# Depthwise circular convolution plus attention block: image rows and scaled filters by transfers, in place of transposed columns

### What does this kernel compute?

```python
# x: (32, 96, 56, 56) f32; gn = group norm over 32 groups of 3 channels
def _L0_conv_ref(x, weight, bias, meta_pe):      # weight (96, 1, 56, 1), meta_pe (1, 96, 56, 1)
    x = x + meta_pe
    x_cat = jnp.concatenate([x, x[:, :, :-1, :]], axis=2)
    out = jax.lax.conv_general_dilated(x_cat, weight, window_strides=(1, 1), padding='VALID',
                                       dimension_numbers=('NCHW', 'OIHW', 'NCHW'), feature_group_count=96)
    return out + bias[None, :, None, None]       # per channel: a circular convolution down each column
x = x + _L0_conv_ref(gn(x), ...)
x = x + _L1_conv_ref(gn(x), ...)                 # tokens: layer norm, MLP, linear attention, projection
```

### What does the change do?

Image 0 is loaded a second time with its rows on the partitions, and so are images 1 to 3, straight from the input. The norm is no longer applied ahead of the convolution. For image 0 a 57th row of the filter (offsets) times a row of ones adds what depends on mean and position, and the scale is applied when the result is added. For images 1 to 3, VectorE writes a scaled filter with the identity folded in (so the product already holds the residual), which is stored in HBM (scaled_d) and loaded back as circulant matrices; the convolved rows are stored in HBM (rows_d) and loaded into x1 with channels on the partitions. The position's own convolution is computed by VectorE once. There are 8 convolution parts for image 0 and 6 for each of the others, the latter all placed in the slots.

```diff
+KEEP_FIRST, KEEP_LAST, KEEP_LATE = 16, 6, 0
+KEEP = dict(mean=4, var=4, conv=2, back=1)
+def opening():
+    aggr, mean, var, offset = gn_steps("in", 0)
+    steps = kept([("pos", 0)] + stats("in", 0) + [aggr, ("pos", 1), mean, ("pos", 2), var, offset] + conv_parts(0))
+    setups = {1: 0, 2: 1, 3: 2, 4: 3, 5: 4}
+    for q, back in enumerate(quads("back", 0)):
+        steps += kept([back]) + ([("setup", setups[q])] if q in setups else [])
+        steps += [("stats", "mid", 0, q - 1)] * (q > 0)
+    aggr, mean, var, shift = gn_steps("mid", 0)
+    next_image = stats("in", 1)
+    steps += [("stats", "mid", 0, QUADS - 1), aggr] + next_image[:2] + kept([mean]) + next_image[2:4] + kept([var]) + next_image[4:]
+    aggr_1, mean_1, var_1, filter_1 = gn_steps("in", 1)
+    return steps + [shift, aggr_1] + kept([mean_1, var_1]) + [filter_1, ("keep", KEEP_LAST)]
+FILL_GAPS = (1, 3, 4, 7, 9, 11)
+PARTS = [
+    (conv_parts(1), 8),
+    (stats("in", 2), 18),
+    (gn_steps("in", 2), 25),
+    (stats("mid", 1), 26),
+    (gn_steps("mid", 1), 33),
+    (conv_parts(2), 40),
+    (stats("in", 3), 46),
+    (gn_steps("in", 3), 53),
+    (stats("mid", 2), 59),
+    (gn_steps("mid", 2), 66),
+    (conv_parts(3), 71),
+    (stats("mid", 3), 88),
+    (gn_steps("mid", 3), 95),
 ]
+            def image_rows(i):
+                for row, low, high in halves(i):
+                    sp.dma_start(xt[i][row:row + S, 0:high - low], rows_of(i, low, high)).then_inc(s_xt[i], 16)
+            def scaled_filter(i):
+                sp.wait_ge(s_scaled, i)
+                sp.dma_start(scaled_d[i - 1], scaled[:, i - 1, :]).then_inc(s_scaled_d[i], 16)
+                sp.wait_ge(s_scaled_d[i], 16)
+                sp.wait_ge(s_conv, part_count(i - 1, parts_of(i - 1) - 1))
+                for row, low, high in halves(i):
+                    first = scaled_d[i - 1].offset + low * G_COLS
+                    sp.dma_start(circ[row:row + S, 0:high - low],
+                                 bass.AP(scaled_d.tensor, first + 1, [[1, S], [G_COLS, high - low], [1, S]])).then_inc(s_circ[i], 16)
...
+            def to_channels(i):
+                sp.wait_ge(s_conv_out, part_count(i, parts_of(i) - 1))
+                for row, low, high in halves(i):
+                    sp.dma_start(rows_d[i - 1, :, low:high], xt[i][row:row + S, 0:high - low]).then_inc(s_rows_d[i], 16)
+                sp.wait_ge(s_rows_d[i], 32)
+                last_row = rows_d[i - 1].offset + (S - 1) * C * S
+                sp.dma_start(x1[:, i, :].rearrange("c (h w) -> c h w", w=S),
+                             bass.AP(rows_d.tensor, last_row, [[S, C], [-C * S, S], [1, S]])).then_inc(s_rows[i], 16)
+            for b, (start, end) in enumerate(BLOCKS):
+                for row, low, high in HALVES_0:
+                    if low + start < high:
+                        sp.dma_start(circ[row:row + S, start:end], circ_d[:, low + start:low + end]).then_inc(s_block[b], 16)
+                        sp.dma_start(xt[0][row:row + S, start:end], rows_of(0, low + start, low + end)).then_inc(s_block[b], 16)
+                if b == 0:
+                    ones(0)
             for dst, src in weights:
                 sp.dma_start(dst, src).then_inc(s_const, 16)
             sp.dma_start(x1[:, 1, :], x_d[1]).then_inc(s_load[1], 16)
+            sp.wait_ge(s_offset, 1)
+            for row, low, high in HALVES_0:
+                sp.dma_start(circ[row + S:row + S + 1, 0:high - low], offsets[low:high, :]).then_inc(s_circ[0], 16)
+            image_rows(1)
+            ones(1)
             sp.dma_start(x1[:, 2, :], x_d[2]).then_inc(s_load[2], 16)
...
+            scaled_filter(1)
+            image_rows(2)
+            ones(2)
+            sp.wait_ge(s_conv_pe, 1)
+            sp.dma_start(x1[:, 3, :], x_d[3]).then_inc(s_load[3], 16)
+            to_channels(1)
+            sp.wait_ge(s_back, quad_count(0, QUADS - 1))
+            image_rows(3)
+            ones(3)
+            for i in (2, 3):
+                scaled_filter(i)
+                to_channels(i)
...
                 pe.matmul(dst[0:C, 0:1], ident[0:C, 0:C], ident[0:C, 0:1], start=True, stop=True)
-                for k in range(n_ch):
-                    c = n_ch * p + k
-                    for r in COLUMNS:
-                        mm = pe.matmul(dst[r:r + S, N * k:N * k + N], circ[r:r + S, c, :], xt[r:r + S, c, w:w + N],
+                for j in range(CONV_CH):
+                    c = CONV_CH * p + j
+                    for row, _, _ in halves(i)[:2 if in_both(i, p) else 1]:
+                        mm = pe.matmul(dst[row:row + S, S * j:S * j + S], circ[row:row + FILTER_ROWS, c, :], xt[i][row:row + FILTER_ROWS, c, :],
                                        start=True, stop=True)
...
-                for k in range(CH):
-                    t = PAIR * SECOND * k
-                    mm = pe.transpose(dst[0:C, t:t + CTOK], xt[:, :, WP * i + CH * q + k], ident[0:CTOK, 0:CTOK])
+                (_, _, middle), (row, _, _) = HALVES_0
+                for k in range(CH * PAIR):
+                    w, to = CH * PAIR * q + k, slice(S * k, S * k + S)
+                    pe.transpose(dst[0:middle, to], rows_0[0:S, w, :], ident[0:S, 0:S])
+                    mm = pe.matmul(dst[middle:C, to], rows_0[row:row + S, w, 0:C - middle], ident[row:row + S, row:row + S], start=True, stop=True)
...
                 if norm == "mid":
-                    dve.wait_ge(s_back_out, quad_count(i, t))
-                    src = quad_rows(i, t)
+                    if i == 0:
+                        dve.wait_ge(s_back_out, quad_count(i, t))
+                    elif t == 0:
+                        dve.wait_ge(s_rows[i], 16)
+                    src = quad_rows(i, t) if i == 0 else x1[:, i, cols(t)]
...
+            def scale_filter(i):
+                filter_level(i)
+                dve.wait_ge(s_gn_a["in"], i + 1)
+                a = gn_a["in"][:, i, :]
+                dve.scalar_tensor_tensor(out=scaled[:, i - 1, 0:2 * S], in0=filt[:, R_TAPS:R_TAPS + 2 * S], scalar=a,
+                                         in1=filt[:, R_EYE:R_EYE + 2 * S], op0=ALU.mult, op1=ALU.add)
+                dve.wait_ge(s_gn_level, i + 2)
+                dve.scalar_tensor_tensor(out=scaled[:, i - 1, 2 * S:G_COLS], in0=gn_level[:, i, :].broadcast_to([C, S]), scalar=a,
+                                         in1=conv_pe[:], op0=ALU.mult, op1=ALU.add).then_inc(s_scaled, 1)
```

More of the change, by code:

```diff
@@ L58, with halves, parts_of, in_both @@
 HM = HIDDEN // 128
[L60 to L63, removed]
 SECOND = 64
 CTOK = SECOND + S
-COLUMNS = (0, SECOND)
+CONV_CH = 8
+HALVES_0 = ((0, 0, SECOND), (SECOND, SECOND, C))
+HALVES = ((0, 0, C // 2), (SECOND, C // 2, C))
+FILTER_ROWS = S + 1
+BLOCKS = [(0, 16), (16, 32), (32, 48), (48, 64)]
+R_TAPS, R_EYE, R_POS = 0, 2 * S, 4 * S
+R_COLS = R_POS + S
+G_COLS = 3 * S
+def halves(i):
+    return HALVES if i else HALVES_0
+def parts_of(i):
+    return (halves(i)[0][2] - halves(i)[0][1]) // CONV_CH
+def in_both(i, p):
+    return CONV_CH * (p + 1) <= halves(i)[1][2] - halves(i)[1][1]
+def part_count(i, p):
+    return sum(parts_of(j) for j in range(i)) + p + 1
 LAG_QKV, LAG_FC2, LAG_KEY, LAG_A, LAG_FOLD, LAG_QA = 1, 2, 2, 2, 3, 9
@@ L113 @@
 PIECES = [(0, 2), (2, 4), (4, 6), (6, 7)]
-GN_STEPS = ["aggr", "mean", "var", "shift"]
+GN_STEPS = {"in": ["aggr", "mean", "var", "offset"], "mid": ["aggr", "mean", "var", "shift"]}
 def gn_steps(norm, image):
-    return [(step, norm, image) for step in GN_STEPS]
+    return [(step, norm, image) for step in GN_STEPS[norm]]
 def stats(norm, image):
     return [("stats", norm, image, t) for t in range(TPI)]
-def quads(kinds, image):
-    return [(kind, image, q) for q in range(QUADS) for kind in kinds]
@@ L130, in columns @@
[L130 to L144, removed]
@@ L147, in conv_parts, with quads @@
[L147 to L160, removed]
+def quads(kind, image):
+    return [(kind, image, q) for q in range(QUADS)]
+def conv_parts(image):
+    return [("conv", image, p) for p in range(parts_of(image))]
@@ L184 @@
[L184 to L207, removed]
@@ new lines @@
+FILL_GAPS = (1, 3, 4, 7, 9, 11)
[13 more added lines that the diff above has]
+    (gn_steps("mid", 3), 95),
+]
+PLACED = sorted(((first + i, step) for steps, first in PARTS for i, step in enumerate(steps)), key=lambda x: x[0])
@@ L332, in build @@
         gn_a = {k: sb(f"gn_a_{k}", [C, B, 1]) for k in NORMS}
-        gn_b = {k: sb(f"gn_b_{k}", [C, B, 1]) for k in NORMS}
+        gn_b = sb("gn_b", [C, B, 1])
+        gn_sd = sb("gn_sd", [C, 1])
+        gn_level = sb("gn_level", [C, B, 1])
         p_tok, p_ch, p_qkv0, p_qkv1, p_hid, p_root, p_conv, p_out = [
@@ L343, in root_parts @@
             return [home[0:TOK, 3 * KH * i + used.start:3 * KH * i + used.stop] for i in range(3)]
-        s_ident, s_vecs, s_const, s_circ = sem("s_ident"), sem("s_vecs"), sem("s_const"), [sem("s_circ0"), sem("s_circ1")]
```

(74 more changed lines are left out.)

153 lines of the change are left out of this document (55 added, 98 removed).

### Where does the old version spend its time?

The page is one execution under the profiler, slowest core; times in us unless marked ns, Lnnn a source line. Parts: engine busy times, 40 slices in busy tenths (PEclk is TensorE's granted clock), DMA queues, the critical chain, the costliest instruction groups (busy, mean ns, idle before and its releaser), DMA issues.

```text
span 387.7 us, 8675 instructions; the slowest of 8 cores (375.7 to 387.7 us)
## 1 busy us (share of the span) xinstructions
PE 352.9 (91%) x2881; PEld 289.2 (75%) x2881; DVE 306.8 (79%) x949; ACT 266.7 (69%) x607; POOL 256.8 (66%) x340
## 2 busy tenths in 40 slices
PE   7696798998999989889999998999999999998985
PEld 2464577886887778778878886888788888886852
DVE  6379267653799989986899999899988888888695
ACT  1378248633887878776878886888788888885152
POOL 8145113002478898876979886898899989987141
PEclk9667799999999999996999999999999999999699
DMA  7998200000000000000000000300000030000016
GB/s 194 223 163 188 52 2 3 2 3 2 2 3 1 1 3 0 2 0 3 0 3 0 3 0 2 124 3 3 1 1 2 3 125 2 0 3 1 2 35 214
DMA packets 3335, 13.26 MB, mean 34 GB/s; under 512 B 1228, under 2 KB 2316, under 8 KB 2604
## 3 DMA queue, kind: packets, MB, share of 16 engines
q1 hardware_dynamic: 3292, 12.72, 13.7%
HBM read 7.91 MB, written 4.82 MB: 33 GB/s over the span
## 4 chain that ended last, share of the span: by engine, by line
PE 57%; DVE 11%; issue 9%; DMA 9%; POOL 8%; ACT 3%; SPq 2%; POOLq 0%; DVEq 0%; ACTq 0%
DMA shared<-in_circ 9%; PE p_out L779 4%; PE p_out L733 4%; PE p_tok L706 4%; PE p_hid L686 3%; PE p_out L686 3%; PE p_hid L687 3%; PE p_hid L688 3%; PE p_out L687 3%; PE p_out L688 3%; PE p_qkv L686 3%; PE p_qkv L687 3%; PE p_qkv L688 3%; PE p_ch L567 2%; PE p_root L640 2%
## 5 line engine op out<-in xcount | busy, mean ns | idle before, releaser
L461 POOL TENSOR_TENSOR hid_lo<-hid,hid_hi 128x448 fp32r<-128x448 f32 x55 | 62.4, 1154 | 0.7 <-ACT hid_hi L1282 0.7
L1275 ACT ACTIVATE hid<-p_hid,b 128x448 f32<-128x448 f32 x84 | 53.6, 638 | 7.4 <-PE p_hid L688 4.7
L1268 ACT ACTIVATE first<-p_qkv 112x192 f32<-112x192 f32 x112 | 36.7, 328 | 31.6 <-PE p_qkv L688 30.1
L1282 ACT CAST hid_hi<-hid 128x448 fp32r<-128x448 f32 x84 | 48.2, 574 | 7.1 <-PE p_out L688 6.2
L1411 POOL TENSOR_TENSOR ln_r<-ln_ve,pool_k 112x4 f32<-112x4 f32 x28 | 28.2, 1008 | 26.6 <-DVE ln_ve L997 26.0
L1420 POOL TENSOR_TENSOR xn_lo<-xn,xn_hi 96x448 fp32r<-96x448 f32 x28 | 31.9, 1139 | 10.6 <-ACT xn_hi L1252 10.5
L1013 DVE TENSOR_REDUCE ss<-first 112x32 f32<-112x384 f32 x56 | 30.6, 547 | 9.8 <-ACT first L1269 9.8
L686 PE MATMUL p_qkv<-w_qkv_lo,xn_hi 128*112 128x288 f32 x112 | 35.7, 319 | 0.0
L1269 ACT COPY first<-p_qkv 112x192 f32<-112x192 f32 x112 | 35.6, 318 | 0.0
L686 PE MATMUL p_out<-hid_lo,w_2p_hi 128*96 128x448 f32 x84 | 31.6, 377 | 3.3 <-issue 3.3
L467 POOL TENSOR_TENSOR shared<-shared,y 112x384 f32<-112x384 f32 x27 | 23.5, 876 | 16.5 <-DVE y L1054 16.5
(11 more groups left out here) (214 smaller groups left out, 1022.7 us busy)
## 6 DMA issues: line engine op xcount, KB each, us to landing
x<-in_x SPq DMA_DIRECT2D x3, 1176.0 KB, 22.7
out<-x SPq DMA_DIRECT2D x3, 1176.0 KB, 5.6
shared<-in_circ SPq DMA_DIRECT2D x2, 1176.0 KB
out<-x SPq DMA_DIRECT2D x7, 168.0 KB, 2.9
x<-in_x SPq DMA_DIRECT2D x3, 336.0 KB, 4.8
hid<-in_fc_w SPq DMA_DIRECT2D x2, 144.0 KB, 5.4
const<-in_consts SPq DMA_DIRECT2D x1, 208.0 KB, 5.5
x<-in_x SPq DMA_DIRECT2D x1, 168.0 KB, 6.5
```

Source lines behind the costliest of these rows:

```text
L461: ops.tensor_tensor(hid_lo[:, m], hid[:, m], hid_hi[:, m].bitcast(F32), ALU.subtract).then_inc(s_hid_lo[m], 1)
L1268: nc.scalar.activation(sqr[:, k, :], src[0:TOK, 0:2 * C], ACT.Square, scale=ROOT_SCALE)
L1275: nc.scalar.activation(hid[:, m], p_hid[:, 0:TILE], ACT.Silu, bias=b_1[:, m:m + 1]).then_inc(s_silu, 1)
L1282: nc.scalar.copy(hid_hi[:, m], hid[:, m]).then_inc(s_hid_hi, 1)
```

### What were the times without the change?

| What | us |
|---|---|
| median of 3 runs | 383.5 |
| profiled execution, span of the slowest core | 387.7 |
| spans of the eight cores in it | 375.7 to 387.7 |
| PE busy in it | 352.9 (91%) |
| DVE busy | 306.8 (79%) |
| ACT busy | 266.7 (69%) |
| POOL busy | 256.8 (66%) |

### What happened to the run time?

Slower: a run takes 11.5% more time than it did.

The changed kernel takes 428.25 us (median of 4, 425.35 to 429.23) against 383.49: a ratio of 1.1151, 95% interval 1.1099 to 1.1202. It is 45 us slower; 371 us was predicted, with a range of 353 to 398.

A forecast was written before the change was run, and what follows sets the result against it. The prediction took the transfer queue as the opening's first bound, then TensorE, ScalarE and VectorE. It summed 383.5 - 19 (opening) - 2 (main-loop trade) + 9 (late transfers) = 371.5 us, predicting 371, range 353 to 398 us.

The forecast's parts named there:

- The transfers ahead of image 0: Opening: about 5.7 MB queued ahead of image 0's first matmul take 36 us, plus 3 for 224-byte pieces: 39 us.
- The parts of image 0: Opening: eight convolution parts at about 1.2 us each (16 overlapped matmuls of 215 ns, one copy of 532 ns), 10 us.
- Seven quads at 0.68 + 0.61 us on VectorE take 9 us: Opening, after image 0's convolution parts: seven quads, priced by their time on VectorE, take 9 us.
- The norms: End of the opening: norms, with seven statistics of image 1 at 0.61 us and its filter, take 12 us.
- The 19 us gain: Opening: tokens start near 70 us where the opening had ended at 89.3 us, 19 us less.
- Transfers that come late: Main loop: image 1's rows some 5 us late, filters of images 1 and 2 some 4 us; 9 us given back.
- The slot of 8.4 us: Main loop: slot length used to size the time image 1's filter (11 us) and convolved rows (18 us) have for transfers.
- The strongest rival: One scattered load takes 18 us, opening saves only 12, loop stalls about 37 us: 408 us; slower by over 2%: 0.24.
- I count 2 us: Main loop: VectorE drops 21 additions, gains 14 statistics; TensorE trades transposes for convolution parts; 2 us saved.

### Why was the prediction wrong?

The forecast was 371 us, faster; the kernel takes 428 us, slower, than the 383.5 us of the kernel before. The outcome has two main causes of about equal size. The first is image 0's way back on TensorE in the opening (its convolved rows are turned back to channels on the partitions): 38.8 us in the profile, of which 26.1 us of run time went when seven of eight column pairs were left out (402.2 us). The second is what the convolution steps cost in the 28 slots of the token pipeline: 32.9 us of run time in the changed kernel and 7.5 in the kernel before, each measured by leaving these steps out. Neither explains the loss alone: with the first almost gone the kernel was still 18.7 us slower, and with the second at the price of the kernel before it would be some 19 us slower, by an estimate from these times (428.3 - 32.9 + 7.5 = 402.9).

**The transfers ahead of image 0: right.** 39 us was forecast for the first product; it starts at 35.2 us, when a small transfer queued behind the large ones lands.

**The parts of image 0: 10 us forecast, 17.1 measured.** The eight convolution parts ran at a granted clock of 0.73 in the mean (a part of 16 products took 1.67 us at 1.2 GHz, where it takes 0.96 at 2.4). Two idle matmuls, whose results nobody uses, stand ahead of each part; between the parts they took 5.1 us that the sum did not hold. The copy behind the last part took 0.91 us, where 0.53 had been read from another copy.

**"Seven quads at 0.68 + 0.61 us on VectorE take 9 us": the step that failed.** A quad is eight columns of the image. This step priced the engine that had been the limit before and left TensorE out. The changed way back no longer turns two columns in one transpose. It takes one transpose and one identity product for each single column, 24 weight loads for 8 columns where the kernel before has 4, and such a pair takes 0.38 us at full clock and 0.545 at half, though its tiles are small. A quad took 3.0 us at full clock and 4.4 at half, against 0.65. The stage came to 38.8 us, while VectorE was busy 8.7: 29.7 us of pairs, 5.1 of weight setup between the quads and 3.3 of idle matmuls ahead of them. The clock made it longer: after an idle stretch of 0.76 us and some six pairs it fell from 2.4 to 1.2 GHz and stayed there to the end of the opening; 50 pairs at 0.545 in place of 0.38 us are 8 us. Four idle matmuls ahead of each quad, in place of one, did not bring it back: with PE busy for 44.5 of 45.3 us the clock was 0.51, and the kernel took 435.4 us. The Trainium skill ("TensorE: Matmul & The Clock Gate", Part 1) says that the throttled clock is the default and activity releases it; here being busy alone did not. What lowered the clock no run shows.

**The norms: 12 us forecast, 11.0 measured.** Slot 0 began at 102 us and not at 70. The 19 us gain became a loss of 12.9.

**Transfers that come late, 9 us: the size was wrong.** A scattered load landed in 9.1 us, less than the 11 to 12 estimated, and TensorE waited for one of them once, 2.0 us. Without the round trips of filters and rows through HBM the kernel took 423.6 us, 4.7 less. The slot of 8.4 us used in the sum was the mean of the first two; the mean of 27 is 9.2 on the same core. The strongest rival, 408 us through 18 us for each load, ended on the right side by a mechanism that did not occur. A variant that let image 1's rows come late, with the parts spread, shows how sharp this edge is: VectorE waited 8.9 us, the tokens with it, 440.8 us.

**"I count 2 us" for the trade in the slots: wrong.** TensorE's convolution time in the slots is about the same in both kernels (21 quads of 0.65 and 4 parts of 0.96 us before, 18 parts of 0.97 after), yet the changed kernel pays 32.9 us and the kernel before 7.5. Counting work as if it were exchanged one for one missed where it stands. The kernel before has four parts and four quads, 6.4 us of TensorE, in slots 0 and 1; they took 16.8 us at a whole clock with this work and 14.5 us at clocks of 0.69 and 0.62 without it. So most of it was hidden, and it kept the clock up. Its slot 2, with two quads, took 8.0 us with them and 8.3 without. In the changed kernel a slot with five parts was filled by TensorE (15.26 us busy of 15.41) and went to 10.42 us without their products: it was paid in full. The 18 parts were worth 13.6 us of run time, the input norms of images 2 and 3, which had been in the opening, 5.2, the round trips 4.7; these overlap and need not add. Setting the parts two gaps apart gave no gain, also where no rows came late and the clock was whole (36.2 us for the three slots of image 3's parts, against 35.1). So the burst alone is not what costs. Where each kernel hides such work and where it pays is shown slot by slot; no experiment moved the work of one kernel to the places of the other, so the cause of the whole difference stays open. Two smaller things lie in the slots as well. One VectorE instruction of 0.25 us took 2.3 us beside GpSimd in one slot of both kernels, and made that slot 12.3 us on one core and not 10.2 as on another. And the clock: with eighteen more idle matmuls ahead of slot 0 the first tokens came 2.5 us later and the slots were 2.0 us shorter (medians of the cores), but a transfer wait was hidden too, so what the half clock costs in the first slots stays open.

### What carries over to other kernels?

When a change alters how an engine does a step, count that engine's instructions anew, also where another engine was the limit: here a pair of small fp32 products cost 0.38 to 0.545 us where a whole transpose of two columns cost 0.16. Before calling moved work even, look at what else stands in the slot that receives it: in a slot that TensorE filled, each product was paid in full. Before calling a slot crowded, compare it on several cores: one instruction that is long on one of them can be the whole difference. The cheapest test of such a trade is to take the steps out of both kernels and compare what is left.

### What did the runs show of the hardware?

- Weight loads of fp32 tiles at full clock took 161 ns for 120x96, 107 ns for 56x64 and 104 ns for 56x32; at half clock the two small ones took 123 and 136 ns.
- The granted clock stood at 0.51 for 45 us with PE busy 98% of the time, in small fp32 products mixed with idle matmuls of 512 columns; in a run of 22 idle matmuls alone it came back.
- Scattered loads in 224-byte pieces took 9.1 us for 1.2 MB, 1.6 times a whole-row store of that size, which runs in the other direction. Leaving out the stores and reloads of three filters and three images' rows beside the slots gave back 4.7 us in all.
- Issuing the loads of one image's rows (two transfers, 224-byte pieces) kept the issuing engine busy for 3.7 to 10.8 us; issuing the load of the convolved rows, in pieces of the same size, took 0.32 us. Why they differ stays open.
- A VectorE instruction on two SBUF tiles of 96x96 began within 10 ns of two GpSimd instructions on two cores of the same run. On one it took 0.25 us, on the other 2.37 us, as long as both of them together (2.25 us).
